# Attention of three batches in a two-ahead order, with values weighed in three products of rounded parts in two groups of four

**Profile.** One profiled execution on the slowest core, in us unless ns is written; L12 is line 12 of the kernel. 1 busy time (PEld: TensorE's weight loads), 2 busy tenths in 40 slices (PEclk: granted clock), 3 DMA queues, 4 the chain that ended last, 5 costly groups with the idle time before them and its releaser, 6 DMA issues.

```text
span 1902.6 us, 22060 instructions
## 1 busy us (share of the span) xinstructions
PE 1777.0 (93%) x7392; PEld 1274.8 (67%) x7392; DVE 1331.6 (70%) x2654; ACT 976.2 (51%) x1958; POOL 691.4 (36%) x468
## 2 busy tenths in 40 slices
PE   8997988998989899999999999999999999999898
PEld 3433466676756676777767877777767877777576
DVE  6998887878776669878776598877865353434422
ACT  5656365656654446656644465665642344444322
POOL 3677433535563523323322233333312222222122
PEclk9997999999999999999999999999999999999899
DMA  7757534254374644233254533323343442332341
GB/s 294 282 204 281 211 146 171 81 194 165 118 297 149 236 174 160 101 149 138 101 221 155 215 111 149 133 106 149 150 160 133 177 155 89 133 133 89 133 148 51
DMA packets 38416, 306.68 MB, mean 161 GB/s; under 512 B 4624, under 2 KB 5008, under 8 KB 20640
## 3 DMA queue, kind: packets, MB, share of 16 engines
q1 hardware_dynamic: 35712, 286.36, 40.2%
q10 hardware_dynamic: 2592, 18.93, 2.8%
HBM read 230.82 MB, written 74.45 MB: 160 GB/s over the span
## 4 chain that ended last, share of the span: by engine, by line
PE 59%; DVE 17%; ACT 7%; DVEq 7%; POOL 5%; issue 3%; DMA 2%; ACTq 1%; POOLq 0%; SPq 0%
PE ps L1421 13%; PE ps L1423 12%; PE ps L1422 12%; PE ps L1466 7%; PE ps L1498 4%; POOL sh L557 3%; PE ps L1402 3%; DVEq L112 2%; PE ps L1413 2%; DVE qk L980 2%; DVE m L109 2%; PE ps L1564 2%; DVE PrPT L1004 2%; ACT signs L736 1%; DVE wkv L1094 1%
## 5 line engine op out<-in xcount | busy, mean ns | idle before, releaser
L1421 PE MATMUL ps<-xh,w 128*128 128x512 f32 x768 | 304.7, 397 | 5.9 <-ACT rc L888 2.7
L557 POOL TENSOR_TENSOR sh<-sh,rope 128x512 f32<-128x512 f32 x128 | 185.4, 1449 | 324.4 <-ACT sh L775 271.4
L1422 PE MATMUL ps<-xl,w 128*128 128x512 f32 x768 | 300.2, 391 | 0.0
L1423 PE MATMUL ps<-xh,w 128*128 128x512 f32 x768 | 300.0, 391 | 0.0
L784 ACT ACTIVATE PrPT<-ps,nmax 128x128 f32<-128x128 f32 (+3 forms) x256 | 132.6, 526 | 140.4 <-DVE nmax L996 139.5
L736 ACT ACTIVATE signs<-tk,cand,sgn 128x512 bf16<-128x512 f32 x186 | 150.4, 813 | 78.7 <-DVE cand L1035 62.3
L1466 PE MATMUL ps<-qk 128*128 128x128 f32 (+3 forms) x512 | 172.6, 457 | 19.3 <-DVE qk L980 19.3
L1421 PE MATMUL ps<-w,oh 128*128 128x512 f32 x448 | 183.7, 410 | 6.5 <-POOL ol L578 3.7
L573 POOL TENSOR_TENSOR ol<-of,oh 128x512 fp32r<-128x512 f32 x64 | 83.8, 1310 | 262.5 <-ACT oh L799 262.5
L1421 PEld LDWEIGHTS ps<-xh,w 128*128 128x128 f32 x768 | 144.5, 188 | 49.9 <-issue 9.8
L1423 PE MATMUL ps<-w,ol 128*128 128x512 f32 x448 | 175.0, 391 | 0.0
(11 more groups left out here) (197 smaller groups left out, 3643.9 us busy)
## 6 DMA issues: line engine op xcount, KB each, us to landing
w<-w_scratch SPq DMA_DIRECT2D x78, 2048.0 KB, 7.9
w_scratch<-w SPq DMA_DIRECT2D x18, 2048.0 KB, 10.5
ws<-in_wset SPq DMA_DIRECT2D x36, 512.0 KB, 5.9
kvr_scratch<-h SPq DMA_DIRECT2D x48, 256.0 KB, 6.5
w_scratch<-w ACTq DMA_DIRECT2D x6, 2048.0 KB, 12.1
wkv<-kvr_scratch SPq DMA_DIRECT2D x16, 768.0 KB, 5.2
qk<-in_wset ACTq DMA_DIRECT2D x10, 512.0 KB, 6.1
sim_scratch<-simst SPq DMA_DIRECT2D x4, 1024.0 KB, 9.3
```

The costliest lines, as they stand in the source:

```text
L557: tt(sh[:, a, :], sh[:, a, :], rope[:, 1, :], ALU.mult).then_inc(s_rs, 1)
L1421: mm(dst, ah, bh, start=start, stop=False, skip_group_check=True)
L1422: mm(dst, ah, bl, start=False, stop=False, skip_group_check=True)
L1423: ins = mm(dst, al, bh, start=False, stop=stop, skip_group_check=True)
```

**Starting point.**

| What | Value |
|---|---|
| median of three runs | 1913.01 us (1908.66 to 1913.24) |
| the profiled execution's own time | 1904.6 us |
| its span | 1902.6 us |
| TensorE (PE) busy | 1777.0 us, 93% |
| VectorE (DVE) busy | 1331.6 us, 70% |
| ScalarE (ACT) busy | 976.2 us, 51% |
| GpSimd (POOL) busy | 691.4 us, 36% |
| chain that ended last, TensorE's share | 59% |
| granted TensorE clock, mean | 0.983 |
| fp32 weighing of the values (line 1498) | 512 records, 156.1 us |

**Reference program.**

```python
# decoder layer, x of (512, 512) per batch, 16 heads of 128
q = h @ wq + bq;  k = h @ wk + bk;  v = h @ wv + bv
q = q * cos + rotate_half(q) * sin
k = k * cos + rotate_half(k) * sin
scores = where(causal, q @ k.T / sqrt(128), min)
probs = softmax(scores)
out = probs @ v
h = h + out.reshape(s, 2048) @ wo + bo     # then layer norm, experts, layer norm
# for the next batch, beside it: the scan of the recurrent mixer, and
# the 153rd largest of each row of sim (threshold of the adjacency)
```

**Change tried.** In batches 1 to 3 the order within a group is new on every engine. The query and key of a head are projected two heads ahead (for the last two heads of a group these are the first two of the next group, whose query and key weights are now loaded per head in four pairs of 512 KB transfers). A head's slot on TensorE becomes: scores; the weighing of the head before; the query projection; half of the key projection; the transposes; the other half of the key projection. The values of a group stand at its start, the output projection at its end. Scores wait for the copies of the transposed probabilities out of the same banks. In groups 1 and 2 the values and the transposed probabilities are each kept as a rounded high part and a low part, ScalarE writes both the rounded and the full copy, GpSimd subtracts, and 12 fp32r products per head take the place of 4 fp32 ones. VectorE's rounds of the search are dealt out anew, with the same number in all. Batch 0 keeps its order.

```diff
     if b == 0:
         return 1, (1, 1, 1, 0), (1, 1, 1, 2), 1
-    if g == 0:
-        return 0, (1, 1, 1, 0), (0, 1, 0, 1), 0
-    return 1, (1, 1, 1, 0), (1, 1, 1, 1), 1
+    return ((1, (1, 0, 0, 0), (0, 0, 0, 2), 0), (2, (1, 1, 0, 0), (0, 0, 0, 5), 0), (2, (1, 1, 0, 0), (0, 0, 0, 5), 0),
+            (2, (1, 1, 1, 1), (0, 0, 0, 4), 0))[g]
+def in_parts(b, g):
+    return b > 0 and g in (1, 2)
+def heads_in_parts(b, g):
+    return GH * sum(in_parts(i, j) for i in range(B) for j in range(NG) if (i, j) < (b, g))
...
+        PTh = PrPT_hi[:, P * 10:P * 20]
+        PTf, PTl = xn_[:, 0:P * 10], xn_lo[:, 0:P * 10]
+        Vh = Vg_hi[:, 0:TC * D].rearrange("p (t d) -> p t d", t=TC)
+        Vf, Vl = [x[:, :, :].rearrange("p a (c n) -> p (a c) n", c=2) for x in (ws, ws_lo)]
...
+            def load_heads(b, g, heads):
+                for hh in heads:
+                    cols = slice(hh * P, (hh + 1) * P)
+                    for a in range(2):
+                        sp.wait_ge(s_QK, 8 * (NG * b + g - 1) + 8 + 2 * hh + a + 1)
+                        sp.dma_start(w2[:, a, :, :, cols].bitcast(F32), w_d[g, 1 + a][:, :, :, cols]).then_inc(s_wqk_head[hh], 16)
...
+            def values_lo(b, g, t):
+                if in_parts(b, g):
+                    pool.wait_ge(s_Ve, 4 * (b * NG + g) + t + 1)
+                    tt(Vl[:, t, :], Vf[:, t, :], Vh[:, t, :].bitcast(F32), ALU.subtract).then_inc(s_Vs, 1)
+            def probs_lo(b, g, hh):
+                if in_parts(b, g):
+                    for i, cols in enumerate((slice(0, 4 * P), slice(4 * P, 8 * P), slice(8 * P, 10 * P))):
+                        pool.wait_ge(s_PT, 3 * (4 * (b * NG + g) + hh) + i + 1)
+                        tt(PTl[:, cols], PTf[:, cols], PTh[:, cols].bitcast(F32), ALU.subtract).then_inc(s_PTs, 1)
...
+            def pt_out_in_parts(n):
+                for i, (part, cols) in enumerate(((SA, slice(0, 4 * P)), (SB, slice(4 * P, 8 * P)), (SC, slice(8 * P, 10 * P)))):
+                    act.wait_ge(s_T, 3 * n + i + 1)
+                    bank = ps[:, part, 0:cols.stop - cols.start]
+                    nc.scalar.copy(PTh[:, cols], bank)
+                    nc.scalar.copy(PTf[:, cols], bank).then_inc(s_PT, 1)
...
+            def slots_of_group(b, g, more):
+                G = b * NG + g
+                at = counts(b, g)
+                def values_out(t):
+                    act.wait_ge(s_V, 4 * G + 4 + t + 1)
+                    if in_parts(b, g):
+                        nc.scalar.copy(Vh[:, t, :], ps[:, PJ + t, :])
+                        nc.scalar.copy(Vf[:, t, :], ps[:, PJ + t, :]).then_inc(s_Ve, 1)
+                    else:
+                        nc.scalar.copy(Vg[:, t, :], ps[:, PJ + t, :]).then_inc(s_Ve, 1)
+                if g == 0:
+                    for hh in range(2):
+                        swapped(G, g, hh, 0)
+                        if more and hh == 0:
+                            exponentials(4 * b + 4)
+                        swapped(G, g, hh, 1)
+                values_out(0)
+                if "values0" in at:
+                    count(b + 1)
+                values_out(1)
+                if more and g > 0:
+                    exponentials(4 * b + 4 + g)
+                values_out(2)
+                for hh in range(GH):
+                    m, n = 4 * g + hh, 4 * G + hh
+                    G2, g2, h2 = (G, g, hh + 2) if hh < 2 else (G + 1, g + 1, hh - 2)
+                    exps(n)
+                    if hh == 0:
+                        values_out(3)
+                    elif not in_parts(b, g):
+                        ot_out(n - 1, g, hh - 1)
+                    if f"slot{hh}" in at:
+                        count(b + 1)
+                    if m + 2 < HEADS:
+                        swapped(G2, g2, h2, 0)
+                    if hh > 0 and in_parts(b, g):
+                        ot_out(n - 1, g, hh - 1)
+                    if in_parts(b, g):
+                        if g == 1 and hh == 0:
+                            act.wait_ge(s_out, 16 * b)
+                        pt_out_in_parts(n)
+                    else:
+                        pt_out(n)
+                    if m + 2 < HEADS:
+                        swapped(G2, g2, h2, 1)
+                if "out0" in at:
+                    count(b + 1)
+                ot_out(4 * G + 3, g, 3)
+                if "out1" in at:
+                    count(b + 1)
+                if "out2" in at:
+                    count(b + 1)
...
+            def slots_of_group(b, g, more):
+                G, k = b * NG + g, b + 1
+                START, BEFORE, AFTER, _ = rounds(b, g)
+                at = counts(b, g)
+                if more:
+                    exponents(4 * k + g)
+                if g == 0:
+                    for hh in range(2):
+                        rotate(G, g, hh, 0)
+                        rotate(G, g, hh, 1)
+                    moments(h)
+                search(k, START)
+                if "values0" in at:
+                    decide(k)
+                for hh in range(GH):
+                    m, n = 4 * g + hh, 4 * G + hh
+                    G1, g1, h1 = (G, g, hh + 1) if hh < 3 else (G + 1, g + 1, 0)
+                    G2, g2, h2 = (G, g, hh + 2) if hh < 2 else (G + 1, g + 1, hh - 2)
+                    keys = hh > 0 and m + 1 < HEADS
+                    maxima(n)
+                    if keys:
+                        if h1 >= 2:
+                            half_swapped(G1, g1, h1)
+                        cosines(G1, g1, h1, 1)
+                    search(k, BEFORE[hh])
+                    normalise(n)
+                    if keys:
+                        rotated(G1, h1, 1)
+                    if m + 2 < HEADS:
+                        rotate(G2, g2, h2, 0)
+                    if f"slot{hh}" in at:
+                        decide(k)
+                    if g == 0 and hh == 1:
+                        normed_to(("out", b - 1), h, fo).then_inc(s_fin, 1)
+                    if more and hh == 0:
+                        sums(4 * k + g)
+                    if more and hh == 2:
+                        inverse(4 * k + g)
+                    if more and hh == 3 and g > 0:
+                        gated(4 * k + g)
+                if g == 0:
+                    with_bias()
+                if g < NG - 1:
+                    rotate(G + 1, g + 1, 1, 1)
+                if more and g == 0:
+                    gated(4 * k)
+                for i in range(3):
+                    search(k, AFTER[3] // 3 + (i < AFTER[3] % 3))
+                    if f"out{i}" in at:
+                        decide(k)
+                for t in range(TC):
+                    dve.wait_ge(s_O, 4 * G + t + 5)
...
+            def project_head(b, g, hh, a, ks=range(C)):
+                G = b * NG + g
+                n = 4 * G + hh
+                cols = slice(hh * P, (hh + 1) * P)
+                bank = PJ + 2 * (hh % 2) + a
+                if 0 in ks:
+                    if hh >= 2:
+                        pe.wait_ge(s_Ve, 4 * G + 2 * (hh - 2) + a + 1)
+                    elif g > 0:
+                        pe.wait_ge(s_rope, 2 * (n - 2) + 2 + a + 1)
+                    else:
+                        pe.wait_ge(s_Oe, 4 * G + 2 * hh + a + 1)
+                    if g > 0:
+                        pe.wait_ge(s_wqk_head[hh], 32 * ((b - 1) * (NG - 1) + g))
+                    elif hh == 0:
+                        ready(b, g, 1 + a)
+                for k in ks:
+                    if g == hh == a == 0:
+                        pe.wait_ge(s_xs, 8 * b + k + 1)
+                    ins = product(ps[:, bank, :], [(wh[:, a, k, cols], wl[:, a, k, cols], xh[:, k, :], xl[:, k, :])],
+                                  first=k == 0, last=k == C - 1)
+                if C - 1 in ks:
+                    ins.then_inc(s_QK, 1)
...
+                    if behind and t != 1:
+                        pe.wait_ge(s_PT, 3 * (n - 1) + max(t, 1))
...
+            def weigh_values_in_parts(b, g, hh):
+                G = b * NG + g
+                n, done = 4 * G + hh, heads_in_parts(b, g)
+                cols = slice(hh * P, (hh + 1) * P)
+                at = {j: slice(P * o, P * (o + TC - j)) for j, o in enumerate((0, 4, 8, 7))}
+                pe.wait_ge(s_OT, n + 1)
+                for i, j in enumerate((0, 1, 3, 2)):
+                    pe.wait_ge(s_PT, 3 * n + (1, 2, 2, 3)[i])
+                    if hh == 0:
+                        pe.wait_ge(s_Vs, done + j + 1)
+                    for w in (Vh, Vl):
+                        mm(ps[:, PV, j * P:T], w[:, j, cols], PTh[:, at[j]], start=(i == 0 and w is Vh), stop=False,
+                           skip_group_check=True)
+                for i, j in enumerate((0, 1, 3, 2)):
+                    pe.wait_ge(s_PTs, 3 * (done + hh) + (1, 2, 2, 3)[i])
+                    ins = mm(ps[:, PV, j * P:T], Vh[:, j, cols], PTl[:, at[j]], start=False, stop=(i == 3),
```

(167 more changed lines are left out.)

48 lines of the change are left out of this document (33 added, 15 removed).

**Estimate beforehand.** TensorE was taken to set the time where the change acts. About 25 us from the order and 10 us from weighing in parts made 35 us, less 3 us taken back: 1881 us forecast, between 1850 and 1916.

**After the run.** The kernel now needs 1.9% more time.

The changed kernel took 1945.14 us (median of 4 runs, 1943.9 to 1946.14) against 1910.84 us of the kernel before on the same chips (median of 4 runs). The ratio is 1.0193, 95% interval 1.017 to 1.0216: slower by about 34 us, where 1881 us had been forecast. The profiled execution took 1945.51 us, its span is 1943.7 us.

The account below looks back on a forecast made before the run.

Parts of the forecast that it names:

- The 3 us taken back because VectorE is busy 83% of the window: Batches 1 and 2: normalising sharing VectorE with key cosines, ScalarE's double copies and GpSimd's four more subtractions per head cost 3 us.
- The new order should return about 25 us: Batches 1 to 3: TensorE stands an average 0.6 us in each of 48 slots, some 29 us; about 25 us returned.
- Weighing in parts saves 0.4 us per head: Groups 1 and 2: three fp32r products take 1.73 us against 2.40; 0.4 us saved over 24 heads, 10 us.
- The way to the slower side: Softmax cover stays 6.3 us, VectorE's chain grows 1.1 us in 48 slots: 53 us against 35, near 1930 us; slower: 0.16.

**Why the prediction was wrong.**

The prediction said 1881 us; the kernel took 1945 us, outside the range of 1850 to 1916 and on the other side of 1911. Two of its terms failed: the cost set against the gain, 3 us, and the gain of the new order, 25 us.

**The main cause.** GpSimd's subtractions for the low parts fall on VectorE's busiest moments in the attention of batches 1 and 2, where VectorE also works for the next batch. With the subtractions narrowed to one column, and all else left, the kernel took 1916.05 us instead of 1945.14 (1.0029 times the kernel before instead of 1.0193: 1.64 of the 1.93 per cent lost, some 31 us). With that of the first head alone narrowed, in each of the two groups weighed in parts, it took 1929.27 us (1.0114: some 15 us less than the changed kernel). That one runs beside VectorE's two scans and makes them last 2.32 and 2.23 us instead of 1.22 and 1.20. The scans stand ahead of the maxima of the next scores, and TensorE stood 4.16 us in the slot that followed, 2.03 us without the collision. The Trainium skill, page "SBUF — State Buffer", section "Who interferes with whom", says that a VectorE instruction with two SBUF inputs contends with a GpSimd instruction that reads SBUF, and that the order of issue decides which of two that contend is blocked. The traces agree: the first scan began 0.39 us after the first subtraction and lasted 1.10 us longer than alone, while in the kernel before a scan that began 0.11 us ahead of a GpSimd product kept its 1.23 us and the product took 2.18 us instead of 1.27.

The subtractions alone do not make the loss: with VectorE's search rounds left out and the subtractions in full, the scans were as long, but the stall of that slot was 0.56 us and the kernel took 1902.73 us. Between orders that both leave the rounds out, the parts cost 0.8% instead of 1.8%. Of the subtractions' cost, 15.4 us lie in the four slots behind the scans (those of the second head in the two groups weighed in parts, batches 1 and 2, the changed kernel against all subtractions narrowed). Another 8.4 us lie between the last head's scores and the next group's in the same four groups, where the last head's low products wait for them (4.4 us in all); how those 8.4 us split further was not isolated.

**The 3 us taken back because VectorE is busy 83% of the window.** This step failed. The prediction saw the crowded VectorE and GpSimd's four more subtractions per head, and set 3 us against both. The subtractions are worth 31 us together with what follows. The test is batch 3, which has the same order and the same subtractions but no work for a next batch: its attention took 290.0 us with the subtractions and 290.0 without, against 296.3 in the kernel before. GpSimd's busy share was no measure of the risk; whose instructions its own would meet was.

**"The new order should return about 25 us" of TensorE's standing.** Mis-sized. With the new order and fp32 weighing in all groups the kernel took 1911.12 us, ratio 1.0017: nothing was returned. The gain in batch 3 was 4.4 us (296.3 to 291.9), about half of a third of 25. In batches 1 and 2 the order lost 7.5 and 3.1 us. VectorE's search rounds (five in the middle groups) and decisions at a group's end stand in front of the additions that free the next group's banks, and TensorE waited 19.8 us there in all, a wait that the same view of the kernel before does not have. With the search rounds left out this wait was 3.9 us, and the kernel took 0.9874 times the kernel before, against 0.9896 for the old order with the same rounds left out: some 4 us, with intervals that overlap (0.9853 to 0.9895 and 0.987 to 0.9921). So even with VectorE relieved the order returned far less than 25 us. The prediction counted the stalls that the order removes and did not ask what VectorE's queue holds ahead of each wait that the order creates.

**The clock was not in the sum.** Before, the attention of batches 1 and 2 ran at a granted clock of 1.00. In the changed kernel it was 0.96. Behind the stall of 4.16 us the granted clock was 0.57 over 4 us, and behind one of 3.28 us at the group's end it was 0.50: the lower of the two levels, 1.2 GHz instead of 2.4, for most or all of those stretches. The 512-column products there started 0.42 to 0.57 us apart instead of 0.23. The Trainium skill, page "TensorE: Matmul & The Clock Gate", Part 1, says that activity holds the clock up and idleness lets it fall; the trace agrees with the two stalls just told. So a stall of 4 us costs more than 4 us: without the collision the stall was 2.13 us shorter and its slot 3.7 us (17.05 to 13.39), and with all subtractions narrowed the same 7488 records kept TensorE busy 1772.5 us instead of 1788.7. Over the run the mean clock fell from 0.983 to 0.967. As an upper bound, (1 - 0.967) x 1943.7 = 64 us of clock were withheld against (1 - 0.983) x 1902.6 = 32 us before; not all of it met work.

**Weighing in parts saves 0.4 us per head.** This held in kind, at little over half the size. In batch 3 a middle slot, from one head's first score to the next head's, took 11.14 us against 11.37 us with the same order in fp32: 0.23 us instead of 0.4, some 6 us over 24 heads instead of 10. The 2.40 us that the prediction set against the parts was a busy time with a modelled end. From the first start to that of the next product, the fp32 weighing held TensorE 2.02 us (1619.46 to 1621.48) and the weighing in parts 1.91 us (1659.17 to 1661.08).

**The way to the slower side.** The prediction named a longer softmax chain on VectorE, at 1.1 us in each of 48 slots, ending near 1930 us. The place was right, the transposes waiting for the normalising (28.1 us against 9.7). The term was not: batch 3 has the half swap and the cosines in its slots too and became faster. What lengthened the chain was the side work and the collision with GpSimd, in batches 1 and 2 alone. That 1930 us lies nearer to the measured time than the forecast does not come from its mechanism.

**What to carry to other kernels.**

A crowded engine is not priced by its busy share but by what stands in its queue ahead of the one result that the bottleneck waits for. When an order is changed, list for each wait of TensorE what VectorE has to do first. And when work is given to GpSimd because it is idle, ask which VectorE instructions with two SBUF operands will run beside it, above all those ahead of such a wait. A stage without the side work (batch 3 here) is a free control: it shows whether the idea or its surroundings failed.

**What the runs showed of the hardware that was not expected.**

- A VectorE scan of 512 columns took 1.20 to 1.22 us alone and 2.23 to 2.32 us when it began during a GpSimd subtraction of fp32 tiles; the three subtractions (1280 columns) took 5.39 us there and 3.21 to 3.58 us in batch 3, where VectorE has no scan. GpSimd instructions of the same form narrowed to one column left the scans at 1.22 and 1.20 us.
- In the kernel before, a scan that began 0.11 us ahead of a GpSimd product kept its 1.23 us, and the product took 2.18 us instead of 1.27.
- Normalising two tiles of 384 and 512 columns took 0.82 us with the new order and fp32 weighing, and 2.96 us when a sine product and the low part of a head's output ran on GpSimd at that moment. That this is the same effect was seen in the traces only; no run isolated it.
- TensorE's granted clock was 0.57 and 0.50 in the 4 us behind stalls of 4.16 and 3.28 us, and 1.00 behind one of 2.03 us.
- Loading the query and key weights per head, with 79600 packets under 2 KB in the run instead of 5008, made no wait of TensorE's that the profile shows; a transfer of 512 KB landed in 7.0 us.
